# First token group of a macaron block on one Trainium2 core: who normalises it, and where its low half is transposed

### Which function is being tuned?

```python
def ffn(x):                        # x: 4096 x 256, weights 1024 x 256 and 256 x 1024
    x = fwht(x * SU_ug) / 64
    up   = x @ W_up.T   * (Wscale_ug[:1024] * 64)
    gate = x @ W_gate.T * (Wscale_ug[1024:] * 64)
    x = fwht(silu(gate) * up * SU_dp) / 64
    return x @ W_down.T * (Wscale_dp * 64)

def attn(x):                       # x: 16 x 256 x 256, mix matrix upper triangular
    return einsum('bes,st->bet', x, Wr + Wc) + bias   # Wr, Wc: weights times powers of a decay

x = x + 0.5 * ffn(layernorm(x))
x = x + attn(layernorm(x))
x = x + 0.5 * ffn(layernorm(x))
```

### What does the change do?

VectorE now makes `sk` and `cols`, two small scales, ahead of the first sums of the weight fold. ScalarE (rows 0, 1) and VectorE (rows 2, 3) write the normalised first `x` straight into the f16 high half. GpSimd writes the f32 rows `xn`, all four, and VectorE subtracts in two halves to make the low half. On TensorE the low half's transposes stand behind the eight HI-HI products of `first_chunks` and no longer ahead of them, and one of three warm-up matmuls goes. A fold waits for its own `kb`, except in group 0.

```diff
@@ sync: transpose_rows
-                    sp.wait_ge(xhl_ready, X * 2 + h + 1)
+                    sp.wait_ge(xhl_ready, X * 2 + h + 2)
@@ gpsimd
             pool.tensor_tensor(rstd[:, PREP], ve[:, PREP], mhalf[:, :], ALU.pow).then_inc(ln_small[PREP], 1)
-            pool.wait_ge(xhl_ready, 2)
+            pool.wait_ge(ln_small[PREP], 4)
+            for rows in range(TT):
+                pool.tensor_scalar(xn[:, PREP, rows, :], xs[:, 0, rows, :], rstd[:, PREP, rows:rows + 1],
+                                   nmr[:, PREP, rows:rows + 1], ALU.mult, ALU.add).then_inc(xn_ready[PREP], 1)
@@ tensor: w_folds
-                pe.wait_ge(bfl_ready, 2 * q + 2)
                 for kb in range(KB):
+                    pe.wait_ge(bfl_ready, 2 * q + kb + 1)
+                    if q == 0:
+                        pe.wait_ge(bfl_ready, 2)
@@ tensor: x_transposes
-                pe.wait_ge(xhl_ready, h + 1)
+                pe.wait_ge(xhl_ready, 1 if h == HI else 3)
+                pe.wait_ge(x0_hi, HT)
@@ tensor: first_chunks
                         pe.wait_ge(xT0_ready[HI], kb + 1)
                         products(HI, HI, (kind,), kb, kb == 0, False)
+                pe.wait_ge(cols_ready, 1)
+                x_transposes(LO)
                 pe.wait_ge(xT0_ready[LO], 1)
                 products(HI, LO, both, 0, False, False)
@@ tensor: the main list
             w_folds(0)
-            warm_up(3)
+            warm_up(2)
             x_transposes(HI)
             warm_up(2)
-            pe.wait_ge(cols_ready, 1)
-            x_transposes(LO)
             first_chunks()
@@ scalar
             wT0_copy()
-            normalise(PREP, 0, 0, range(HT))
+            sc.wait_ge(ln_small[PREP], 4)
+            for t in range(HT):
+                sc.activation(xhl[:, HI, t, :], xs[:, 0, t, :], ACT.Identity, bias=nmr[:, PREP, t:t + 1],
+                              scale=rstd[:, PREP, t:t + 1]).then_inc(x0_hi, 1)
@@ vector
-            first_sum(0, ALU.add)
-            (nmr)
-            first_sum(1, ALU.subtract)
             (cols, suinv, sums, sk)
+            first_sum(0, ALU.add)
+            (nmr)
+            first_sum(1, ALU.subtract)
             dve.wait_ge(ln_small[PREP], 4)
             for t in range(HT, TT):
-                dve.tensor_scalar(xn[:, PREP, t, :], xs[:, 0, t, :], rstd[:, PREP, t:t + 1], nmr[:, PREP, t:t + 1],
-                                  ALU.mult, ALU.add).then_inc(xn_ready[PREP], 1)
-            split_hi(0)
-            split_lo(0)
+                hi = dve.tensor_scalar(xhl[:, HI, t, :], xs[:, 0, t, :], rstd[:, PREP, t:t + 1], nmr[:, PREP, t:t + 1],
+                                       ALU.mult, ALU.add)
+            hi.then_inc(xhl_ready, 1)
+            dve.wait_ge(x0_hi, HT)
+            dve.wait_ge(xhl_ready, 1)
+            for h in range(2):
+                th = slice(HT * h, HT * h + HT)
+                dve.wait_ge(xn_ready[PREP], HT * h + HT)
+                dve.tensor_tensor(xhl[:, LO, th], xn[:, PREP, th], xhl[:, HI, th], ALU.subtract).then_inc(xhl_ready, 1)
             row_max(1)
```

More of the change, by code:

```diff
@@ L302, in macaron_kernel @@
         x_out = sem("x_out")
+        x0_hi = sem("x0_hi")
         x0_T = sem("x0_T")
@@ L1333, in split_lo @@
             def split_lo(X):
-                dve.wait_ge(xhl_ready, X * 2 + 1)
+                dve.wait_ge(xhl_ready, X * 2 + 2)
                 dve.tensor_tensor(xhl[:, LO], xn[:, PREP], xhl[:, HI], ALU.subtract).then_inc(xhl_ready, 1)
@@ L1359, in first_sum @@
                 dve.tensor_tensor(bfl[:, 0, kb, :], wT0[:, :], QB[0][1][:, :], op).then_inc(bfl_ready, 1)
-            first_sum(0, ALU.add)
-            dve.wait_ge(ln_small[PREP], 2)
-            dve.scalar_tensor_tensor(nmr[:, PREP], mv[:, PREP, :, 0], -1.0, rstd[:, PREP], ALU.mult, ALU.mult)\
-               .then_inc(ln_small[PREP], 2)
-            first_sum(1, ALU.subtract)
             dve.wait_ge(rows_T, 1)
@@ L1371, in _ @@
             dve.tensor_scalar(sk[:, :], cols[:, C_SUG], suinv[:, 0:1], WS / ROW_TOP, ALU.mult, ALU.mult).then_inc(sk_ready, 1)
+            first_sum(0, ALU.add)
+            dve.wait_ge(ln_small[PREP], 2)
+            dve.scalar_tensor_tensor(nmr[:, PREP], mv[:, PREP, :, 0], -1.0, rstd[:, PREP], ALU.mult, ALU.mult)\
+               .then_inc(ln_small[PREP], 2)
+            first_sum(1, ALU.subtract)
             dve.wait_ge(ln_small[PREP], 4)
             for t in range(HT, TT):
-                dve.tensor_scalar(xn[:, PREP, t, :], xs[:, 0, t, :], rstd[:, PREP, t:t + 1], nmr[:, PREP, t:t + 1],
-                                  ALU.mult, ALU.add).then_inc(xn_ready[PREP], 1)
-            split_hi(0)
-            split_lo(0)
+                hi = dve.tensor_scalar(xhl[:, HI, t, :], xs[:, 0, t, :], rstd[:, PREP, t:t + 1], nmr[:, PREP, t:t + 1],
[7 more added lines that the diff above has]
+                dve.tensor_tensor(xhl[:, LO, th], xn[:, PREP, th], xhl[:, HI, th], ALU.subtract).then_inc(xhl_ready, 1)
             row_max(1)
```

### Where does the old version spend its time?

The page is one execution under the profiler, slowest core; times in us unless marked ns, Lnnn a source line. Parts: engine busy times, 40 slices in busy tenths (PEclk is TensorE's granted clock), DMA queues, the critical chain, the costliest instruction groups (busy, mean ns, idle before and its releaser), DMA issues.

```text
span 514.5 us, 8409 instructions
## 1 busy us (share of the span) xinstructions
PE 506.2 (98%) x3138; PEld 309.5 (60%) x3138; DVE 415.5 (81%) x733; ACT 274.8 (53%) x485; POOL 173.6 (34%) x189
## 2 busy tenths in 40 slices
PE   7999999999999999999999999999999999999997
PEld 6545565556655655655665565655556565656686
DVE  8987789898988889798997999997787767465661
ACT  4985676445444363444536356566866576454510
POOL 1998999513032130301514026033513351000000
PEclk9999999999999999999999999999999999999999
DMA  7911020201102020010201304210540154010012
GB/s 263 346 27 22 2 41 2 41 2 22 20 2 41 1 42 0 15 30 0 42 0 22 63 1 65 39 41 1 103 83 1 41 94 94 0 42 0 1 42 83
DMA packets 48210, 22.85 MB, mean 44 GB/s; under 512 B 41997, under 2 KB 44841, under 8 KB 48169
## 3 DMA queue, kind: packets, MB, share of 16 engines
q1 hardware_dynamic: 48168, 22.31, 17.7%
HBM read 7.88 MB, written 4.19 MB: 23 GB/s over the span
## 4 chain that ended last, share of the span: by engine, by line
PE 86%; DVE 7%; POOL 3%; issue 1%; ACT 1%; ACTq 0%; DVEq 0%; POOLq 0%
PE Dn L825 26%; PE G L808 12%; PE U L808 12%; PE T L808 10%; PE G L849 7%; PE U L849 7%; PE T L849 6%; PE G L825 1%; PE Dn L842 1%; PE T L825 1%; POOL wn L415 1%; DVE rmax L1280 1%; DVE xs L1486 1%; POOL wds L438 1%; DVE act L1438 1%
## 5 line engine op out<-in xcount | busy, mean ns | idle before, releaser
L825 PE MATMUL Dn<-wdn,act 128*128 128x256 f16 x1200 | 147.4, 273 | 1.4 <-DVE xs L1486 0.7
L825 PEld LDWEIGHTS Dn<-wdn,act 128*128 128x128 f16 x1200 | 117.2, 98 | 36.6 <-issue 1.4
L1105 ACT ACTIVATE act<-a 128x512 f16<-128x512 f32 x74 | 46.3, 629 | 74.5 <-DVE a L1433 54.4
L808 PE MATMUL G<-xT,wug 128*128 128x512 f16 x336 | 81.8, 379 | 0.3 <-DVE wug L1293 0.3
L808 PE MATMUL U<-xT,wug 128*128 128x512 f16 x336 | 81.7, 379 | 0.0
L530 POOL TENSOR_TENSOR nmean<-mv,mone 128x4 f32<-128x4 f32 x23 | 5.5, 237 | 190.0 <-DVE mv L1323 189.8
L1151 ACT ACTIVATE sil<-G,sug 128x512 f32<-128x512 f32 x58 | 39.5, 683 | 41.6 <-PE G L808 41.6
L808 PE MATMUL T<-xT,wug 128*128 128x512 f16 x264 | 60.6, 379 | 0.0
L808 PEld LDWEIGHTS U<-xT,wug 128*128 128x128 f16 x336 | 32.9, 98 | 38.9
L1438 DVE SCALAR_TENSOR_TENSOR act<-act,a 128x512 f16<-128x512 f16 x74 | 54.2, 741 | 0.0
L808 PEld LDWEIGHTS G<-xT,wug 128*128 128x128 f16 x336 | 32.7, 98 | 29.9 <-DVE wug L1293 0.8
(11 more groups left out here) (241 smaller groups left out, 857.0 us busy)
## 6 DMA issues: line engine op xcount, KB each, us to landing
xs<-in_L_attn_x_dram SPq DMA_DIRECT2D x7, 512.0 KB, 11.4
out_dram<-xs SPq DMA_DIRECT2D x14, 256.0 KB, 2.1
wn<-in_L_ffn_W_up_dram SPq DMA_DIRECT2D x4, 256.0 KB, 4.3
wn<-in_L_ffn_W_gate_dram SPq DMA_DIRECT2D x4, 256.0 KB, 4.5
wds<-in_L_ffn_W_down_dram SPq DMA_DIRECT2D x2, 512.0 KB, 6.8
xs<-in_L_attn_x_dram SPq DMA_DIRECT2D x2, 256.0 KB, 4.1
out_dram<-xs SPq DMA_DIRECT2D x4, 128.0 KB, 1.9
xT<-xhl SPq DMA_TRANSPOSE x19, 3.0
```

Source lines behind the costliest of these rows:

```text
L808: mm = pe.matmul(banks[bank_of(K)][:, :], wug[:, kind, w, kb, c * P:(c + 1) * P], xT[:, fs, h, :, kb, :], start=(n == 0), stop=(n == 5))
L825: mm = pe.matmul(into[t // 2][:, (t % 2) * D:(t % 2 + 1) * D], acts[SLOT_OF[K]][:, a, t * P:(t + 1) * P], wdn[:, c, w, :], start=(c == 0 a ...
L1105: sc.activation(acts[SLOT_OF[K]][:, HI], a32_of[A32_SLOT[N]], ACT.Copy, scale=1.0 / LO_UP)\
```

### How long did it take before?

| what | value |
|---|---|
| median of 3 runs | 517.06 us (516.62 to 517.56) |
| profiled execution: its own time | 516.4 us |
| profiled execution: span of the trace | 514.5 us |
| TensorE (PE) busy | 506.2 us, 98% of the span |
| VectorE (DVE) busy | 415.5 us, 81% |
| ScalarE (ACT) busy | 274.8 us, 53% |
| GpSimd (POOL) busy | 173.6 us, 34% |
| granted TensorE clock | 1.00 in every stretch |
| TensorE busy, 0 to 8 us | 6.27 of 8.00 us |
| TensorE busy, 8 to 14 us | 5.03 of 6.00 us |
| TensorE busy, 14 to 23 us | 9.00 of 9.00 us |
| TensorE busy, 23 to 28 us | 4.68 of 5.00 us |
| TensorE busy, 28 to 50 us | 22.00 of 22.00 us |
| TensorE busy, 50 to 60 us | 9.30 of 10.00 us |

### Did it help?

Change in run time: +0.25%.

The changed kernel took 517.89 us (median of 12 runs, 517.49 to 518.58), the kernel before 516.37 us in the 12 runs beside it (516.27 to 517.56). The ratio is 1.0025 with a 95% interval of 1.0016 to 1.0034: slower by about 1.3 us. The ratio is not the quotient of the two medians, which differ by 1.52 us; both values lie inside the interval (0.8 to 1.8 us).

A forecast was written before the change was run, and what follows sets the result against it. The prediction took TensorE, busy 98% of the span, as the bound. Chunk 2's gate ending near 26.25 and not 24.9 us gave +1.35 us, with nothing behind to recover it: 518.4 us, range 517.1 to 519.5.

The forecast's parts named there:

- TensorE is full, so an early delay reaches the end: TensorE, busy 98% of the span and gapless from 14 to 23 us: an early delay reaches the end almost unabsorbed.
- The direct f16 rows bring nothing: Start of the first chunks: VectorE's cast goes, but high-half transposes start at 12.80 us because of folds and warm-ups, not data.
- one warm-up less and no low-half transposes in front bring the eight products forward by about 0.3 us: TensorE, first chunks: the eight HI-HI products come about 0.3 us earlier, paced by ScalarE's two copies.
- The diff's earlier `sk`: VectorE, ahead of the weight fold's sums: brings nothing, since its user waits for the fold.
- ScalarE's low-half copies start near 16.25 us, the scaling near 17.25 us: ScalarE's list: copies start at 16.25 not 14.41 us, second-group scaling at 17.25 not 15.36 us; about 1.9 us later.
- TensorE stalls about 0.6 us for a copy: TensorE, after the moved low-half transposes: a first stall of about 0.6 us for a copy, then paced by the scaling.
- The second group's transposes end near 19.3 us: TensorE, second weight group: transposes end near 19.3 us and not 18.3 us, +1.0 us.
- ScalarE is still 1.9 us late at the second group's high half, so chunk 2 starts near 24.95 us: Chunk 2's wait for the second group's high half: moves from 22.95 to about 24.95 us.
- The wait for the weights' low half in chunk 2 goes: Chunk 2's gate products: the earlier wait, until 24.30 us, goes; the gate ends near 26.25 and not 24.9 us.
- Sum +1.35 us, 518.4 us: Whole kernel: +1.35 us with nothing behind to take it back; slower by over 0.2% given 0.68.
- The other side: ScalarE's idle stretches before chunk 2 absorb its delay, only the 0.3 us forward counts: 516.8 us; no separate chance stated.
- The rival that the cost came from GpSimd's f32 rows: GpSimd's rows delay VectorE's low half and row maxima: 1.0 to 1.5 us remains with the move undone; no chance stated.

### Why was the prediction right?

**The main cause** is the new place of the low half's transposes on TensorE, behind the eight HI-HI products. ScalarE's list holds the low-half copies ahead of the scaling of the second weight group, so ScalarE idled 2.08 us for transposes that it used to find done. Everything behind them was late: the scaling by 1.98 us, the second group's high half, for which chunk 2 of the products waits, by about 1.5 us at its end, and the end of the kernel by 1.17 us. With this move alone, put into the kernel before, the kernel took 518.41 us against 516.51 us (ratio 1.0033, 1.0021 to 1.0044); with the move alone taken out of the changed kernel it took 516.88 us (1.0007, 0.9998 to 1.0016); with the transposes behind four products and not eight, 517.01 us (1.0010, 1.0001 to 1.0019). The changed kernel itself: 517.89 us against 516.37 us (1.0025).

The Trainium skill, page "Perfetto Trace Analysis", section "Tensor Engine Instruction (MATMUL, LD_WEIGHTS)", says that ScalarE, VectorE and GpSimd execute strictly first in, first out. The trace agrees: with the move alone, the scale factors were done at 15.04 us (14.86 + 0.18), yet the scaling started at 17.57 us, behind the copies for which ScalarE stood idle until 16.61 us.

Point by point; times of the changed kernel are put on the clock of the one before by taking off 0.53 us, by which its first fold started later in the profiled execution.

- *TensorE is full, so an early delay reaches the end.* Right. The delay was 1.15 us at chunk 2's up products and 1.17 us at the end of the span; from 60 to 500 us TensorE was busy 438.24 us before and 438.23 us after.
- *The direct f16 rows bring nothing; one warm-up less and no low-half transposes in front bring the eight products forward by about 0.3 us.* Near in size: they start at 13.96 us (14.49 - 0.53) and not 14.20 us, 0.24 us sooner. Of the two parts, the transposes gave almost nothing: with them moved alone the products started 3.83 us behind the fold and not 3.86 us, as TensorE then waited 0.27 us for ScalarE's first copy. The move alone, with three warm-ups, cost 1.37 us from fold to chunk 2, and the whole change 1.15 us: these 0.22 us are what the rest of the change gave. With the transposes ahead of the products again, the rest gave only 0.04 us. The diff's earlier `sk` was not run apart; its user waited 0.8 us for the fold in both traces, as forecast.
- *ScalarE's low-half copies start near 16.25 us, the scaling near 17.25 us.* Measured 16.38 and 17.34 us.
- *TensorE stalls about 0.6 us for a copy.* Measured 0.68 us.
- *The second group's transposes end near 19.3 us.* Measured 19.54 us (18.86 + 1.21 - 0.53), 1.25 us later than before and not 1.0 us.
- *ScalarE is still 1.9 us late at the second group's high half, so chunk 2 starts near 24.95 us.* This was mis-sized: chunk 2 started at 24.43 us (24.96 - 0.53), 1.48 us late and not 2.0 us. ScalarE was 1.64 us late at the start of that half (23.64 - 0.53 against 21.47 us) and 1.49 us at its end. It had won back part of its lateness: its copies and the next scaling follow each other closely where there were short waits before (0.18 us for TensorE ahead of one copy), and the split that took 1.42 us took 1.27 us.
- *The wait for the weights' low half in chunk 2 goes, which takes part of it back.* It shrank and did not go: the weight load ahead of the last two gate products idled 0.48 us and not 0.81 us, and from the start of the gate products to the start of the up products passed 1.47 us and not 1.80 us; 1.29 us is their time without a wait. So 0.33 us came back (1.48 us late, then 1.15 us), where the forecast had 0.65 us come back (2.0 us late, then 1.35 us). Part of that 0.65 us is no saving: the forecast's 26.25 us is 1.3 us behind its start, which is the time to the start of the next products; the 24.9 us beside it is a modelled end, 0.15 us behind that start (24.75 us). Counted alike its sum is +1.5 us.
- *Sum +1.35 us, 518.4 us.* Measured +1.15 us in the trace, about 1.3 us by the ratio. That the sum came so near is partly luck: the lateness of chunk 2 was put 0.5 us too high and what comes back 0.3 us too high, and the two cancel in part. The absolute forecast started from a median of three runs, 517.06 us; twelve runs gave 516.37 us.
- *The other side: ScalarE's delay is absorbed before chunk 2.* Only about 0.5 us of 1.98 us was: ScalarE was 1.49 us late at the end of the high half, and nothing behind chunk 2 absorbed more.

The rival that the cost came from GpSimd's f32 rows is ruled out as a main cause: VectorE's low half of `x` waits for them (0.40 and 0.46 us), and the second group's scale factors are computed 5.53 us behind the fold and not 4.52 us (`rinv`: 16.40 - 10.87, 14.86 - 10.34), but ScalarE asks for them only at 7.00 us. Of that 1.01 us, 0.42 us is there with the transposes ahead of the products again too (15.79 - 10.85 = 4.94 us); the other 0.59 us is one short VectorE instruction that took 0.76 us and not 0.17 us (last section). With the transposes ahead again, what is left of all this is 0.2 us at the scaling and nothing at chunk 2. Had that instruction been slow there too, the factors would have been done near 16.56 us (15.79 + 0.18 + 0.59) and the scaling, which started at 16.07 us, would have waited for them by about 0.5 us. That is an estimate; no trace shows such an execution, so that the rest of the change costs a few tenths of a microsecond in some executions is not excluded.

### What carries over to other kernels?

Before an operation is moved back on one engine, look at who consumes it and at what stands behind that consumer in its own list: the cost here, 1.17 us at the end, came not from the 0.5 us of transposes but from a third, unrelated step that was held up by 2 us. The producer was moved behind 1.7 us of products. Such a move can gain only where the consumer's list has other work to do first. Behind half of these products it still cost 0.54 us at the end of the trace, though the other half covered the copy for TensorE. Putting the scaling ahead of the low-half copies in ScalarE's list is the other way; it was not tried here, and in the changed kernel it could have started at 16.58 us at the earliest, when its factors were done, and not at 17.87 us. And where the bottleneck engine has no slack behind the start, compare traces from the first common event, not from the span's start.

### What did the runs show of the hardware?

The start of TensorE varies from execution to execution, ahead of all that differs between these kernels. The first 28 matmul records of f32 128x128 (the same instructions in each) took 4.74 us in one execution and 6.10 us in another:

```profile
1.64 4.74 PE L704 MATMUL G<-ident 128*128 128x128 f32 x28 [1.64 <-DVE ident L1265]
```

```profile
1.64 6.10 PE L711 MATMUL G<-ident 128*128 128x128 f32 x28 [1.64 <-DVE ident L1275]
```

The first is the kernel before, the second the changed kernel, both from their timelines. In the kernel before, TensorE has 7 matmul records from 3 to 4 us, 9 in the next stretch of 1 us and 12 in the one behind it; in the changed kernel it has 6 or 7 in each up to 7 us and 9 from 7 to 8 us. The granted clock stands at 1.00 throughout, so its row does not explain the two paces. The 28 records took 5.22 us with the move alone, 6.08 us with the transposes ahead again and 6.03 us behind four products. The 5.22 us cost nothing: the first fold started at 10.35 us, as the transposes in between ended at 8.11 us in both that kernel and the kernel before. The three starts of 6.0 us or more, all in kernels with the change's other parts, put the fold at 10.80 to 10.87 us.

The Trainium skill, page "TensorE: Matmul & The Clock Gate", section "Part 1: The HAM clock gate (the 'warmup' mystery)", says that the number of slow matmuls at the start differs from run to run of one kernel. By that the pace here and the spread of the times (516.27 to 517.56 us for the kernel before) could have one source, which these runs do not prove. That the change's other parts themselves cause the late step was not tried; the fastest runs speak against it. They lie 1.22 us (changed), 1.42 us (move alone), 0.13 us (transposes ahead again) and 0.55 us (behind four products) above the fastest of the kernel before, and the traces, counted from the first fold, give 1.17, 1.39, -0.01 and 0.54 us. So the fastest execution of each kernel behaves as if all had started alike.

A VectorE instruction on 4 elements per partition took 0.76 us in one execution and 0.17 us in another, with GpSimd at work in both. The first line is the changed kernel, the second the same with the transposes ahead again:

```profile
15.60 0.76 DVE L1296 TENSOR_SCALAR rmax<-rmax 128x4 f32<-128x4 f32 x1
```

```profile
15.59 0.17 DVE L1296 TENSOR_SCALAR rmax<-rmax 128x4 f32<-128x4 f32 x1
```

It took 0.30 us in the kernel before and with the move alone, and 0.76 us behind four products. Where it took longer than 0.17 us, it ended within 0.03 us of the end of the GpSimd instruction beside it: at 14.83 us in the kernel before, where that one ran from 14.07 to 14.80 us, and at 16.29 us behind four products, where it ran from 15.54 to 16.26 us. In the fast case the two started within 0.01 us of each other (15.59 and 15.60 us), as they also did in the changed kernel (15.60 and 15.61 us), so a hundredth of a microsecond may decide. Here it was off the critical chain. That GpSimd causes it is an inference: no run took GpSimd's work away.
